# A GNN and mixture-of-experts layer on one core: another PSUM bank for odd routed pieces of the tail, one high and low copy for a step's tiles, and routed rows mixed two to three steps sooner

## The edit

- `MIX_AT`: the six late mixes move from steps 143, 145, 147, 149, 151, 153 to 140, 142, 144, 146, 149, 151.
- `SLOT`: hidden tiles get buffer slots such that the two tiles of one step lie side by side, and VectorE copies both with one cast and one subtraction (128x512 in place of twice 128x256), once both ReLUs are done; the buffers' waits follow the slots.
- `apart` and `y_bank`: an odd piece whose projections all lie after step 128 and before step 137 is summed in `y_of[0]`, the first dense bank, and not in `ps_y`. Of the 22 pieces that is piece 17 alone. The first projection of piece 18 then waits for the eviction of piece 16, and the first dense projection for that of piece 17.

```diff
--- before.py
+++ after.py
@@ -100,6 +100,7 @@
     STEPS = ready
     N_MAIN = sum(len(v) for n, v in at_step.items() if n < C * S)
     END = DENSE_0 + HALVES + 1
+    MIX_AT = [DENSE_0 + k for k in (3, 5, 7, 9, 12, 14)]
     assert STEPS + 2 + LAG < END
 
     def tiles(n):
@@ -107,6 +108,17 @@
         return at_step.get(n, [])
 
     STEP_OF = {m: n for n, ms in at_step.items() for m in ms}
+    SLOT, SLOTS = {}, 0
+    for n in sorted(at_step):
+        if len(at_step[n]) == 2 and SLOTS % 2:
+            SLOTS += 1
+        for m in at_step[n]:
+            SLOT[m] = SLOTS
+            SLOTS += 1
+
+    def last_in_slot(m, size):
+
+        return max((i for i in range(m) if SLOT[i] % size == SLOT[m] % size), default=None)
 
     def turned_at(n):
 
@@ -117,6 +129,11 @@
     def projected(n):
 
         return [m for m in range(M_T) if STEP_OF[m] + (LAG if C * S - 1 <= STEP_OF[m] < DOUBLE_0 else 1) == n]
+
+    def apart(j):
+
+        ns = [n for n in range(STEPS + LAG) for m in projected(n) if PIECE_OF[m] == j]
+        return j % 2 == 1 and ns[0] > C * S and ns[-1] < DENSE_0
 
     def half_at(n):
 
@@ -370,6 +387,17 @@
                 skip_runtime_bounds_check_because="the table is clamped where it is written")
             return dict(zip(ms, values))
 
+        APART = [apart(j) for j in range(N_P)]
+        assert any(APART)
+
+        def y_bank(j):
+
+            return y_of[0] if APART[j] else ps_y[:]
+
+        def before_in_bank(j):
+
+            return max((i for i in range(j) if APART[i] == APART[j]), default=None)
+
         def z_of(m):
 
             n = STEP_OF[m]
@@ -659,10 +687,10 @@
                     own.update(load_owners(mybir.EngineType.Activation, owner, BATCH_OF[m], E_N - 1))
                 e = own[m]
                 act.wait_ge(z_ps, tiles(STEP_OF[m])[-1] + 1)
-                if m >= 2:
-                    act.wait_ge(hl_ok, m - 1)
+                if last_in_slot(m, 2) is not None:
+                    act.wait_ge(hl_ok, last_in_slot(m, 2) + 1)
                 for f in range(FB):
-                    mm = A.activation(h_f[:, m % 2, f * P:(f + 1) * P], z[:, f * P:(f + 1) * P], ACT.Relu,
+                    mm = A.activation(h_f[:, SLOT[m] % 2, f * P:(f + 1) * P], z[:, f * P:(f + 1) * P], ACT.Relu,
                                       scale=1.0 / W_SCALE, bias=b1c[:, f * E_N:(f + 1) * E_N][:, bass.ds(e, 1)])
                 mm.then_inc(h_ok, 1)
 
@@ -868,19 +896,19 @@
             def project(m, e):
 
                 j, k = PIECE_OF[m], m - PIECE_OF.index(PIECE_OF[m])
-                if k == 0:
-                    pe.wait_ge(y_ev, j)
+                if k == 0 and before_in_bank(j) is not None:
+                    pe.wait_ge(y_ev, before_in_bank(j) + 1)
                 pe.wait_ge(hl_ok, m + 1)
-                o = ps_y[:, k, :]
+                o = y_bank(j)[:, k, :]
                 M.matmul(o, ones3[:], b2_p[:].rearrange("p a d -> p (a d)")[:, bass.ds(e, P)],
                          start=True, stop=False, skip_group_check=True)
                 for f in range(FB):
                     d = slice(f * E_N * D, (f + 1) * E_N * D)
                     wh, wl = w2h[:, d][:, bass.ds(e, D)], w2l[:, d][:, bass.ds(e, D)]
                     w = slice(f * P, (f + 1) * P)
-                    M.matmul(o, h_h[:, m % 4, w], wh, start=False, stop=False, skip_group_check=True)
-                    M.matmul(o, h_h[:, m % 4, w], wl, start=False, stop=False, skip_group_check=True)
-                    mm = M.matmul(o, h_l[:, m % 4, w], wh, start=False, stop=(f == FB - 1),
+                    M.matmul(o, h_h[:, SLOT[m] % 4, w], wh, start=False, stop=False, skip_group_check=True)
+                    M.matmul(o, h_h[:, SLOT[m] % 4, w], wl, start=False, stop=False, skip_group_check=True)
+                    mm = M.matmul(o, h_l[:, SLOT[m] % 4, w], wh, start=False, stop=(f == FB - 1),
                                   skip_group_check=True)
                 mm.then_inc(y_ps, 1)
 
@@ -904,6 +932,8 @@
                 v = e % 2
                 y = y_of[v]
                 if f == 0:
+                    if e == 0:
+                        pe.wait_ge(y_ev, max(j for j in range(N_P) if APART[j]) + 1)
                     if e == 1:
                         pe.wait_ge(g_rd, C)
                     if e >= 2:
@@ -1130,14 +1160,16 @@
                     dve.wait_ge(pv, n - ER + 1)
                 V.tensor_tensor(e_l[:, u], e_f[:, n % 2], e_h[:, u], ALU.subtract).then_inc(el_ok, 1)
 
-            def hidden(m):
-
-                dve.wait_ge(h_ok, m + 1)
-                if m >= 4:
-                    dve.wait_ge(y_ps, m - 3)
-                V.tensor_copy(h_h[:, m % 4], h_f[:, m % 2])
-                dve.drain()
-                V.tensor_tensor(h_l[:, m % 4], h_f[:, m % 2], h_h[:, m % 4], ALU.subtract).then_inc(hl_ok, 1)
+            def hidden(ms):
+
+                k, u = SLOT[ms[0]] % 4, SLOT[ms[0]] % 2
+                h, f = slice(k, k + len(ms)), slice(u, u + len(ms))
+                dve.wait_ge(h_ok, ms[-1] + 1)
+                if last_in_slot(ms[-1], 4) is not None:
+                    dve.wait_ge(y_ps, last_in_slot(ms[-1], 4) + 1)
+                V.tensor_copy(h_h[:, h], h_f[:, f])
+                dve.drain()
+                V.tensor_tensor(h_l[:, h], h_f[:, f], h_h[:, h], ALU.subtract).then_inc(hl_ok, len(ms))
 
             def evict(j):
 
@@ -1145,7 +1177,7 @@
                 dve.wait_ge(y_ps, FIRST_TILE[g] + k + n)
                 if j >= 2:
                     dve.wait_ge(ys_out[j % 2], 16 * (j // 2))
-                V.tensor_copy(y_s[:, j % 2, 0:n, :], ps_y[:, 0:n, :]).then_inc(y_ev, 1)
+                V.tensor_copy(y_s[:, j % 2, 0:n, :], y_bank(j)[:, 0:n, :]).then_inc(y_ev, 1)
 
             def mix(v):
 
@@ -1398,8 +1430,8 @@
                     finish(c)
                 if n < C * S - 2:
                     low(n + 2)
-                for m in tiles(n):
-                    hidden(m)
+                if tiles(n):
+                    hidden(tiles(n))
                 if c == 0 and 3 <= p < 3 + PIECES:
                     weights_low(p - 3)
                 if c == 0 and LOW_B2 <= p < LOW_B2 + 3:
@@ -1429,7 +1461,7 @@
                 if p is not None and p % FB == FB - 1:
                     dense_mix(p // FB)
                 for v in range(V_TAIL, V_ALL):
-                    if n == DENSE_0 + 6 + 2 * (v - V_TAIL):
+                    if n == MIX_AT[v - V_TAIL]:
                         mix(v)
             dve.drain().then_inc(done, 1)
 # ---- launch: one core; inputs and outputs as the reference has them ----
```

## The computation

```python
def gnn(features, adj, Wq, Wk):
    Qn = cos_normalize(features @ Wq.T); Kn = cos_normalize(features @ Wk.T)
    att = softmax(where(adj > 0, Kn @ Qn.T, -9e15), axis=1)
    prop = att @ features
    has = (adj.sum(axis=1) > 0)[:, None]
    return 0.5 * where(has, prop, features) + 0.5 * features

def ffn(x, Wg, bg, bias, W1, b1, W2, b2):      # 8 experts, 128 -> 256 -> 128, top 2
    vals, idx = top_k(x @ Wg + bg + bias, 2)
    w = softmax(vals)
    combine = (one_hot(idx, 8) * w[..., None]).sum(axis=1)
    h = relu(einsum('td,edh->teh', x, W1) + b1)
    y = einsum('teh,ehd->ted', h, W2) + b2
    return einsum('ted,te->td', y, combine)

x = x + gnn(layernorm(x), adj, Wq, Wk)
x = x + ffn(layernorm(x), Wg, bg, bias, W1, b1, W2, b2)
```

## Where the time went without the edit

| what | before |
|---|---|
| time, median of 3 | 620.06 us |
| the profiled execution's own time | 623.18 us |
| its span | 621.4 us |
| TensorE matmul busy | 558.0 us (90%) |
| VectorE busy | 490.5 us (79%) |
| ScalarE busy | 428.9 us (69%) |
| GpSimd busy | 203.3 us (33%) |
| mean granted TensorE clock | 0.977 of full speed |
| chain that ended last | TensorE 64%, VectorE 11%, issue 11%, GpSimd 5% |

### Profiler output for the unedited kernel

One profiled execution on the slowest core, in us unless ns is written; L12 is line 12 of the kernel. 1 busy time (PEld: TensorE's weight loads), 2 busy tenths in 40 slices (PEclk: granted clock), 3 DMA queues, 4 the chain that ended last, 5 costly groups with the idle time before them and its releaser, 6 DMA issues.

```text
span 621.4 us, 17997 instructions
## 1 busy us (share of the span) xinstructions
PE 558.0 (90%) x6728; PEld 432.2 (70%) x6827; DVE 490.5 (79%) x1137; ACT 428.9 (69%) x744; POOL 203.3 (33%) x185
## 2 busy tenths in 40 slices
PE   2565799999999998999999999999999989978984
PEld 1454577777777776777777767787777767756652
DVE  6989577797588797667877887879778978866777
ACT  2577688777777776777777776777777666646763
POOL 4787100020020176000301764403007755601731
PEclk9879799999999999999999999999999999998998
DMA  9800667885345555455534565543435632223352
GB/s 284 267 1 2 197 187 219 255 257 195 137 159 194 179 192 178 155 170 171 171 138 169 200 205 183 167 167 128 175 124 184 215 134 66 74 64 88 88 140 68
DMA packets 67237, 98.59 MB, mean 159 GB/s; under 512 B 4153, under 2 KB 48977, under 8 KB 67153
## 3 DMA queue, kind: packets, MB, share of 16 engines
q1 hardware_dynamic: 62752, 89.92, 44.5%
q0 software_dynamic: 3584, 7.35, 3.9%
q10 hardware_dynamic: 816, 0.16, 0.1%
HBM read 80.63 MB, written 16.78 MB: 157 GB/s over the span
## 4 chain that ended last, share of the span: by engine, by line
PE 64%; DVE 11%; issue 11%; POOL 5%; DVEq 4%; ACT 3%; DMA 2%; ACTq 0%
PE ps_s L770 9%; PE ps_o L828 8%; PE ps_o L833 8%; PE ps_s L765 7%; PE ps_o L831 7%; PE ps_s L768 7%; PE ps_s L769 5%; POOL xs_rows L558 4%; PE ps_y L881 2%; PE ps_y L875 2%; PE ps_z L863 1%; PE ps_y L882 1%; PE ps_t L844 1%; PE ps_y L883 1%; DVE e_l L1346 1%
## 5 line engine op out<-in xcount | busy, mean ns | idle before, releaser
L643 ACT ACTIVATE e_f<-ps_s 128x512 f32<-128x512 f32 x256 | 152.5, 597 | 102.1 <-PE ps_s L770 100.0
L1131 DVE TENSOR_TENSOR e_l<-e_f,e_h 128x1024 bf16<-128x1024 f32 x128 | 159.5, 1246 | 71.5 <-ACT e_h L645 66.0
L828 PE MATMUL ps_o<-xa,e_h 128*128 128x129 f16 x1024 | 180.7, 221 | 0.3
L833 PE MATMUL ps_o<-xa,e_l 128*128 128x129 f16 x1024 | 180.8, 220 | 0.0
L831 PE MATMUL ps_o<-xl,e_h 128*128 128x128 bf16 x1024 | 180.6, 219 | 0.0
L645 ACT ACTIVATE e_h<-e_f 128x1024 f16<-128x1024 f32 x128 | 135.3, 1057 | 4.1
L828 PEld LDWEIGHTS ps_o<-xa,e_h 128*128 128x128 f16 x1024 | 100.1, 98 | 8.0 <-issue 1.7
L831 PEld LDWEIGHTS ps_o<-xl,e_h 128*128 128x128 f16 x1024 | 100.5, 98 | 6.3
L765 PE MATMUL ps_s<-mask_i,noedge 128*128 128x128 bf16 x1024 | 100.0, 221 | 3.1 <-ACT kqh L619 2.4
L770 PE MATMUL ps_s<-kqh,kql 128*128 128x512 f16 x256 | 97.8, 382 | 5.1 <-issue 0.2
L558 POOL DMA_INDIRECT xs_rows<-w_in,idx x56 | 64.6, 1153 | 111.7 <-issue 111.7
(11 more groups left out here) (206 smaller groups left out, 1021.9 us busy)
## 6 DMA issues: line engine op xcount, KB each, us to landing
adj_in<-in_adj_dram SPq DMA_DIRECT2D x32, 2048.0 KB
xs_rows<-xs SPq DMA_DIRECT2D x18, 256.0 KB, 8.8
xs<-xs_rows SPq DMA_DIRECT2D x18, 256.0 KB, 9.0
ys_rows<-w_in SPq DMA_DIRECT2D x18, 256.0 KB, 2.4
base<-in_x_dram SPq DMA_DIRECT2D x4, 512.0 KB, 6.7
w_in<-in_L_ffn_W_dram SPq DMA_DIRECT2D x4, 512.0 KB, 13.1
out_dram<-base SPq DMA_DIRECT2D x8, 256.0 KB
xs_rows<-w_in,idx POOLq DMA_INDIRECT x56
```

The costliest lines, as they stand in the source:

```text
L643: A.activation(e_f[:, n % 2, b * CH:(b + 1) * CH], ps_s[:, v % 3, :], ACT.Exp, scale=SC).then_inc(e_ok, 1)
L828: M.matmul(ps_o[:, s, 0:D + 1], e_h[:, u, w], tile(xa, j), start=(j == 0 and s % 2 == 0), stop=False, skip_group_check=True)
L833: mm = M.matmul(ps_o[:, s, 0:D + 1], e_l[:, u, w], tile(xa, j), start=False, stop=True, skip_group_check=True)
L1131: V.tensor_tensor(e_l[:, u], e_f[:, n % 2], e_h[:, u], ALU.subtract).then_inc(el_ok, 1)
```

## Forecast, written ahead of the run

VectorE was taken as the limit from 595.6 to 618.6 us. Mixes -2.5 us (-2 x 1.5 + 0.5), bank -0.2, joint copies -0.2, gathered rows +0.4: sum -2.5 us, 617.5 us, range 615.9 to 619.0 us.

## On the chip

Run time stayed within half a per cent, down by 0.42%.

The kernel after takes 618.95 us (median of 20 runs, 617.99 to 620.28), timed beside 20 runs of the kernel before with a median of 621.42 us (619.68 to 625.18). The ratio is 0.9958, with a 95% interval from 0.9945 to 0.9972: faster by 0.42%, 2.6 us (the two medians lie 2.5 us apart). The profiled execution has a span of 616.9 us (before 621.4 us).

A forecast was written before the change was run, and what follows sets the result against it.

The forecast's parts named there:

- the bank: First projection of piece 18: starts without the 0.55 us eviction, but the joint copy ahead waits for both ReLUs; -0.2 us.
- 1.5 us for a mix: Stretch from 595.6 to 618.6 us, limited by VectorE: two of six mixes taken out save 2 x 1.5 us.
- mixes which stay there only change places: Stretch limited by VectorE: the four mixes that stay in it only change places; no time counted for them.
- The mixes in the gaps: VectorE's idle gaps before the limited stretch: one mix overfills the 0.92 us gap by about 0.5 us; the 2.04 us gap's costs nothing.
- The gathered rows: End of the kernel: the last mix can't start before about 611.5 us, against 611.1 us by VectorE's order; adds 0.4 us.
- The joint copies: VectorE's copies of two tiles at once: save some 0.2 us each, mostly where it is idle; -0.2 us in all.

## Afterwards

### Why the total was right and two of its terms were not

Some words for what follows. The tail is what runs from step 128 on, and its residual is an operation of VectorE near its start, from which times in it are counted; a piece is up to four routed tiles that are projected into one PSUM bank and copied out (evicted) together; the dense stretch is the tail's last part, from VectorE's low part of step 143 to the end of the last dense mix, in which one half of a dense expert is computed in each step. A low part is VectorE's operation that a half's projection on TensorE waits for, and a mix adds gathered routed rows into the result (1.3 us on VectorE).

**The outcome.** The prediction said 617.5 us from 620.06, 2.5 us less; measured were 2.6 us less (0.42%, 0.28 to 0.55%). Direction and size of the difference are right, but by errors that cancel, and that is luck. The absolute time, 618.95 us, is 1.45 us above the forecast and just inside its range, as the kernel before took 621.42 us beside it and not 620.06. The prediction put nearly all of the gain down to the mixes and 0.2 us to the bank. Of the 2.04 us by which the trace shortens the tail, 1.2 us came with the bank and 0.9 us with the mix steps.

**The main cause: the bank, and the clock behind it.** The prediction counted the end of one wait for an eviction of 0.55 us, less a longer copy, as 0.2 us. The size of that direct part was right: counted from the residual at the start of the tail, the first projection of piece 18 starts 0.22 us sooner with the bank alone. The way was another: the eviction held TensorE up for only 0.10 us there, since without it TensorE still stood idle for 1.05 us, and 0.12 us had been won before. But what follows depends on TensorE's clock. Before, TensorE stood idle for 1.15 us there, after a stretch of short bursts, and then ran at the lower level, 1.2 GHz, for some 3 us (granted clock 0.50 from 569.84 to 571.84 us). With the bank alone the idle time was 1.05 us, the clock stayed at 1.00, and the tail was 1.21 us shorter, the time 0.9977 of before (0.9957 to 0.9996). With the bank taken out of the kernel after, the clock fell to 0.50 again, the tail was 1.33 us longer, and the time was 0.9992 of before (0.997 to 1.0013) in place of 0.9958. The drop isn't certain: it came at this place in four of the five profiles without the bank and in none of the three with it. The fifth, the kernel before with only the mixes moved (all of them to steps behind this place), had none, though TensorE stood idle for 1.16 us there, and took 0.91 us less from the residual to the eviction of piece 18 (25.37 against 26.28 us). These are the rows of its clock, 21 to 23 us after the residual, and of that stretch's two ends:
```profile
570.13:572.13 2.00, 2.00 (x21) 1.12 (x19) 0.55 (x3) 1.31 (x5) 0.72 (x1) 1.00 0.37 106
```
```profile
549.13 1.14 DVE L1188 SCALAR_TENSOR_TENSOR base<-xn,self_w,base 128x128 f32<-128x128 f32 x4
...
574.50 0.68 DVE L1149 COPY w_in<-ps_y 128x512 f32<-128x512 f32 x1
```
That 0.9 us is the price of a drop at this place, and about 0.3 us is the bank's own (25.37 against 25.08 us). The Trainium skill, "TensorE: Matmul & The Clock Gate", Part 1, says that the window in which the clock's monitor looks at activity is free-running, so that the number of slow matmuls of one and the same kernel varies from run to run; it says so of a kernel's start. The traces agree for a place inside the kernel, with a drop in four of five profiles behind the same wait; that the window's position decides here isn't shown.

**The term that was too large: 1.5 us for a mix.** The prediction read the dense stretch, 23 us with hardly a gap on VectorE, as limited by VectorE, and so valued two mixes taken out of it at 3 us. This step failed. With the mixes of steps 143 and 145 left out of the kernel before the stretch was only 0.59 us shorter, 0.3 us a mix, and VectorE waited for ScalarE instead. The steps are held by a loop of almost the same length as VectorE's work. One turn of it in the kernel before, the first row being that of VectorE:
```profile
598.16 0.69 DVE L1346 TENSOR_TENSOR e_l<-e_f,e_h 128x512 bf16<-128x512 f32 x1 [0.17 <-issue]
```
```profile
598.91 0.23 PE L917 MATMUL ps_o<-w2h,e_h 128*128 128x128 f16 x1 [1.05 <-DVE e_l L1346]
...
599.59 0.38 PE L897 MATMUL ps_z<-kqh,w1h 128*128 128x512 f16 x1
```
```profile
600.44 0.69 ACT L720 ACTIVATE e_f<-ps_z,b1c 128x512 f32<-128x512 f32 x1 [1.19 <-PE ps_z L899]
601.16 0.63 ACT L725 ACTIVATE e_h<-e_f 128x512 f16<-128x512 f32 x1
```
These are the low part of a half; its projection on TensorE; behind it in TensorE's order the hidden product of the half two steps on; that half's ReLU on ScalarE; and its high part. That is 3.6 us and a hand-over of 0.1 us until the next low part of the loop can start, for two steps: 1.85 us a step, which is what the kernel without the two mixes shows (596.03, 597.88, 599.69, 601.57 us). With a mix every second step VectorE needs 2.0 us a step. The Trainium skill, "PSUM — Partial Sum Buffer", Engine vs sequencer instructions, says that matmuls start and complete in program order; the traces agree, since every projection that waited for its low part held up the hidden product behind it. When that product was put ahead of the projection in the kernel after, the stretch fell from 22.05 to 20.77 us, and behind its first step no low part waited for ScalarE any more.

**Placement inside the stretch costs.** The prediction said that mixes which stay there only change places. They do not come free: two of them moved from steps without a dense mix to steps with one. Between the low part of step 143 and that of step 152 the kernel after has four mixes in place of five and yet takes 19.07 us in place of 18.43 us. No run moved these two mixes alone; this is read from the traces. This is VectorE of the kernel after around the first such step:
```profile
593.90 0.69 DVE L1378 TENSOR_TENSOR e_l<-e_f,e_h 128x512 bf16<-128x512 f32 x1 [0.76 <-ACT e_h L753]
594.51 1.12 DVE L1384 SCALAR_TENSOR_TENSOR base<-ps_o,cw,base 128x128 f32<-128x128 f32 x4
595.75 1.31 DVE L1191 SCALAR_TENSOR_TENSOR base<-adj_in,gw,base 128x128 f32<-128x128 f32 x4
597.23 1.36 DVE L1378 TENSOR_TENSOR e_l<-e_f,e_h 128x512 bf16<-128x512 f32 x2 [0.17 <-issue]
```
and TensorE and ScalarE behind it:
```profile
598.04 0.23 PE L947 MATMUL ps_o<-w2h,e_h 128*128 128x128 f16 x1 [1.58 <-DVE e_l L1378]
```
```profile
599.57 0.69 ACT L748 ACTIVATE e_f<-ps_s,b1c 128x512 f32<-128x512 f32 x1 [2.04 <-PE ps_s L927]
```
The next low part comes 3.33 us after the one before it (3.33 and 3.34 us also in the two other kernels with the new steps and TensorE's old order), the loop stands still meanwhile, and in the steps without a mix that follow it can't catch up (one low part waits 0.95 us for ScalarE). What the stretch gains, it gains at the very end: behind the last low part there is no loop any more, and the mix that left step 153 gives back its full 1.56 us (from the start of the last low part to the end, 4.54 us before and 2.98 us after). 1.56 less 0.64 is the 0.92 us.

**The mixes in the gaps.** The prediction counted 0.5 us for the one at step 140 and nothing for the one at step 142. Together they cost less: from the eviction of piece 18 to the low part of step 143 the kernel after takes 20.58 us in place of 20.50 us. In the kernel before with only the mixes moved it was 22.06 us: there the clock fell to 0.50 behind an idle time of 0.99 us that ended between the two mixes, this part took 1.5 us more than in the other kernels with the new steps, and the tail stayed as long as before (69.80 against 69.75 us). The three other profiles with the new mix steps had no such drop.

**The gathered rows.** The prediction added 0.4 us because the last mix would wait for its rows until about 611.5 us. That wait did not come: the gather ended its issue at 605.70 us, 59.37 us after the residual and not 60.62 us as before, since evictions came sooner. The mix started at 609.50 us, 63.17 us after the residual, where VectorE's order alone as the prediction had it would give 62.2 us, because the stretch ahead was slower than assumed. The wait did come, 0.58 us of it, when TensorE's order was changed; in that execution the gather was also 1.06 us later than in the kernel after.

**The joint copies.** The prediction counted them as 0.2 us of gain. Alone they made the tail 0.31 us longer: a pair now waits for both ReLUs, and TensorE's idle time ahead of the first projection of piece 18 was 1.38 us in place of 1.15 us. With the bank they cost nothing up to the eviction of piece 18 (25.08 us with and without them).

**What stays open.** With the joint copies alone the kernel took 0.9973 of the time of before (0.9955 to 0.9992), though its one trace shows a longer tail; with joint copies and new mix steps, without the bank, it was 0.9992 (0.997 to 1.0013), so the gain isn't repeated. The three parts taken one by one gave 0.9, 1.4 and 1.7 us in time, 4.0 us together against 2.6 us for the whole, and each with an interval over 2 us wide. Single traces can't say how often the clock falls in the first 546 us; up to there the profiles of before and after differ by 2.5 us, and the granted clock was lower before in part of it. That the bank prevents the drop rather than making it rarer isn't shown either. The mean granted clock of all timed executions speaks for the drop in two comparisons of three. A stretch of 3.4 us at half the clock, as before shows it (0.68, 0.50 and 0.96 in three stretches of 2 us), makes 0.0028 of the mean over the whole kernel, by an estimate from these rows. The mean was 0.9846 in the kernel after (20 executions) against 0.9810 (12) with the bank taken out, in another session, and 0.9822 (12) with the bank alone against 0.9795 (35) for before; but 0.9815 (11) with TensorE's order changed, which has the bank, against 0.9811 (22) for before.

### What to carry to other kernels

An engine without gaps isn't yet the limit: follow one piece of work round its loop (low part, projection, next product in TensorE's order, ReLU, high part) and compare that length with the engine's own work for the same steps; work taken out is worth only the difference (0.15 us a step here), but its full length where the loop has ended. Put side work where the engine has least else to do in the step, because one overlong step (3.33 us) stops the loop and isn't made up. Where an engine waits for a piece of work, see what stands behind that wait in its order and put what is ready ahead of it (22.05 to 20.77 us for the dense stretch here). A wait of TensorE in a stretch of short bursts may cost several times its own length if the clock falls behind it: look at the granted clock behind such a wait, in more than one execution.

### What the runs showed of the hardware

Behind the wait ahead of the first projection of piece 18, TensorE's granted clock stayed at 1.00 in three profiles with an idle time of 1.05 us; with one of 1.15 to 1.38 us, ending 0.07 to 0.48 us later in the tail, it fell to 0.50 in four profiles of five. The length of the idle time alone doesn't tell: one of 1.16 us had no drop behind it, and one of 0.99 us at another place had one. The drop cost 0.9 us at the first place, and with the other went 1.5 us. The same kernel's executions spread over 5.5 us (619.68 to 625.18 us) before and 2.3 us (617.99 to 620.28 us) after.
